# Four PSUM banks for the first 20 attention maxima, and late loads behind the first shift rows

## What was changed

The first 20 maxima of batch 0 take the two maxima banks and the two scores' banks in turn, and each waits for the last maximum that used the same bank, if there is one. The first user of each scores' bank waits for the earlier reader of that bank instead. The first two scores wait for the last of the 20 maxima in their bank. SyncE waits until the first shift rows have landed before it issues the loads of the embedding weights and output biases.

```diff
--- before.py
+++ after.py
@@ -222,8 +222,19 @@
 
 
         M_COUNT = H * TT
+        START_MAXIMA = HG * TT + 4
+
+
         M_BANK = [i % M_BANKS for i in range(M_COUNT - 1)] + [1]
-        M_AGO = [next(a for a in range(1, M_COUNT) if M_BANK[i - a] == M_BANK[i]) for i in range(M_COUNT)]
+        M_START = [(m_ps + s_ps)[i % (M_BANKS + 2)] for i in range(START_MAXIMA)]
+
+        def maximum_bank(b, i):
+            return M_START[i] if b == 0 and i < START_MAXIMA else m_ps[M_BANK[i]]
+
+        def maximum_ago(b, i):
+            same = [a for a in range(1, M_COUNT * b + i + 1) if
+                    maximum_bank((M_COUNT * b + i - a) // M_COUNT, (M_COUNT * b + i - a) % M_COUNT) is maximum_bank(b, i)]
+            return same[0] if same else None
 
         VW = DH + 1
         v_heads = v_aug[:, :, 0:H * VW].rearrange("p t (h d) -> p t h d", d=VW)
@@ -343,8 +354,6 @@
             return ap.rearrange("p (g h d) -> p g d h", g=G, h=HG)
 
         FILM_STEPS = 11
-        START_MAXIMA = HG * TT + 4
-
         def maxima_at(b, k, place):
 
 
@@ -517,6 +526,7 @@
 
             for g in range(3):
                 fill_group(0, g, True)
+            sp.wait_ge(c_in[0], 32)
             for i, w in enumerate((emb_w0, emb_w1)):
                 sp.dma_start(embw[:, i, :, :], w.rearrange("(c p) n -> p c n", p=P)).then_inc(emb_in, 16)
             for i, v in enumerate((out_b0, out_b1)):
@@ -1129,7 +1139,7 @@
 
                     dve.wait_ge(S["c_mm"], at("c_mm", b, g - 1))
                 dve.wait_ge(S["m_mm"], at("m_mm", b, TT * h + t + 1))
-                dve.tensor_reduce(negmax[:, g % 2, TT * j + t:TT * j + t + 1], m_ps[M_BANK[TT * h + t]][:, :], AX.X,
+                dve.tensor_reduce(negmax[:, g % 2, TT * j + t:TT * j + t + 1], maximum_bank(b, TT * h + t)[:, :], AX.X,
                                   ALU.max, negate=True).then_inc(S["m_red"], 1)
 
             def step(b, k, first, last):
@@ -1388,10 +1398,17 @@
                 if t == 0 and j == 0:
                     pe.wait_ge(fill[h // HG], 160 * (b + 1))
                 i = TT * h + t
-                if not (isinstance(b, int) and M_COUNT * b + i < M_AGO[i]):
-
-                    pe.wait_ge(S["m_red"], at("m_red", b, i - M_AGO[i] + 1))
-                pe.matmul(m_ps[M_BANK[TT * h + t]][:, :], qs[g][0:ROWS_SCORE, j, P * t:P * t + P],
+                ago = maximum_ago(b, i)
+                if ago is not None:
+
+                    pe.wait_ge(S["m_red"], at("m_red", b, i - ago + 1))
+                elif maximum_bank(b, i) is s_ps[0]:
+
+                    pe.wait_ge(S["qk_lo"], 2)
+                elif maximum_bank(b, i) is s_ps[1]:
+
+                    pe.wait_ge(bias_set, 5)
+                pe.matmul(maximum_bank(b, i)[:, :], qs[g][0:ROWS_SCORE, j, P * t:P * t + P],
                           ks[g][0:ROWS_SCORE, j, :], start=True, stop=True).then_inc(S["m_mm"], 1)
 
             def scores(b, k, j):
@@ -1400,7 +1417,10 @@
                 g, c = k // TT, k % TT
                 if c == 0 and j == 0:
                     pe.wait_ge(c_in[g % 2], 32 * (2 * b + g // 2 + 1))
-                if not (isinstance(b, int) and 64 * b + HG * k + j < 2):
+                if isinstance(b, int) and 64 * b + HG * k + j < 2:
+
+                    pe.wait_ge(S["m_red"], max(i for i in range(START_MAXIMA) if M_START[i] is s_ps[j]) + 1)
+                else:
 
                     pe.wait_ge(S["exp"], at("exp", b, HG * k + j - 1))
                 pe.matmul(s_ps[j % 2][:, :], ks[g][0:ROWS_SHIFTED, j, P * c:P * c + P],
```

## The program it belongs to

```python
def layer0(x, emb, src_mask, ...):
    xn = layer_norm(x, norm_w, norm_b)
    q = (xn @ q_w + q_b).reshape(Bx, Tx, H, -1)
    k = (xn @ k_w + k_b).reshape(Bx, Tx, H, -1)
    att = jnp.einsum('bnhl,bmhl->bnmh', q, k)
    att = att + (1.0 - mask) * -1000000.0
    att = jax.nn.softmax(att, axis=2)
    v = ((xn @ v_w + v_b) * src_mask[:, :, None]).reshape(Bx, Tx, H, -1)
    y = jnp.einsum('bnmh,bmhl->bnhl', att, v).reshape(Bx, Tx, Dx)
    e = jax.nn.silu(emb) @ emb_w + emb_b
    scale, shift = jnp.split(e[:, None, :], 2, axis=2)
    h = layer_norm(y, sb_norm_w, sb_norm_b) * (1.0 + scale) + shift
    return x + jax.nn.silu(h) @ out_w + out_b
```

## Where the time went without the edit

| | before |
|---|---|
| time, median of 3 runs | 467.38 us (467.08 to 467.57) |
| the profiled execution: its own time | 468.81 us |
| the profiled execution: span | 467.1 us |
| granted TensorE clock, mean | 0.94 of full speed |
| busy: TensorE, VectorE, ScalarE | 90%, 72%, 57% of the span |
| matmuls of the maxima (L1394) | 256, 481 ns each on average |
| reductions of the maxima (L1132) | 256, 685 ns each on average |

### Its profile

The page is one execution under the profiler, slowest core; times in us unless marked ns, Lnnn a source line. Parts: engine busy times, 40 slices in busy tenths (PEclk is TensorE's granted clock), DMA queues, the critical chain, the costliest instruction groups (busy, mean ns, idle before and its releaser), DMA issues.

```text
span 467.1 us, 6615 instructions
## 1 busy us (share of the span) xinstructions
PE 419.2 (90%) x2149; PEld 260.4 (56%) x2149; DVE 337.7 (72%) x784; ACT 267.0 (57%) x496; POOL 100.2 (21%) x215
## 2 busy tenths in 40 slices
PE   7775999999979999969889999699989996889887
PEld 4462455544536666635556676356456662467766
DVE  7766889878777887747868777757877843187574
ACT  4400587646686758565595676575856777520502
POOL 5890220000062600031252400220432002221000
PEclk9966799999999999979989999979999997989997
DMA  5547200412410032112500050203200000120001
GB/s 185 174 146 248 92 4 1 139 49 92 147 58 3 1 97 89 47 47 79 173 3 1 4 180 5 93 2 126 80 1 1 1 3 1 45 69 0 0 2 45
DMA packets 22256, 29.58 MB, mean 63 GB/s; under 512 B 3327, under 2 KB 12362, under 8 KB 22222
## 3 DMA queue, kind: packets, MB, share of 16 engines
q1 hardware_dynamic: 20462, 27.57, 18.2%
q10 hardware_dynamic: 1664, 1.59, 1.1%
q0 software_dynamic: 96, 0.00, 0.0%
HBM read 9.75 MB, written 2.10 MB: 25 GB/s over the span
## 4 chain that ended last, share of the span: by engine, by line
PE 69%; DVE 14%; ACT 6%; issue 4%; DMA 3%; POOL 3%; SPq 0%; ACTq 0%; DVEq 0%
PE w_ps L1226 16%; PE m_ps L1394 13%; PE y_ps L1422 12%; PE s_ps L1406 10%; PE w_ps L1248 5%; DVE negmax L1132 5%; PE y_ps L1210 3%; DVE stats_last L883 2%; PE w_ps L1335 2%; ACT probs L798 1%; ACT zn L770 1%; PE s_ps L1226 1%; PE m_ps L1226 1%; PE w_ps L1346 1%; DMA q_stack<-crow_lo 1%
## 5 line engine op out<-in xcount | busy, mean ns | idle before, releaser
L1132 DVE TENSOR_REDUCE negmax<-m_ps 128x1 f32<-128x512 f32 x256 | 170.4, 685 | 67.3 <-PE m_ps L1394 66.2
L798 ACT ACTIVATE probs<-s_ps 128x512 f32<-128x512 f32 x256 | 147.4, 598 | 100.2 <-PE s_ps L1406 99.1
L1394 PE MATMUL m_ps<-k_stack,q_stack 126*128 126x512 f32 x256 | 121.7, 481 | 12.5 <-DVE negmax L1132 8.7
L1406 PE MATMUL s_ps<-q_stack,k_stack 128*128 128x512 f32 x256 | 105.9, 419 | 5.4 <-DMA q_stack<-crow_lo 2.8
L1394 PEld LDWEIGHTS m_ps<-k_stack,q_stack 126*128 126x128 f32 x256 | 50.9, 200 | 83.2 <-DVE negmax L1132 60.2
L1422 PE MATMUL y_ps<-probs,v_aug 128*32 128x512 f32 x512 | 72.1, 631 | 0.0
L1406 PEld LDWEIGHTS s_ps<-q_stack,k_stack 128*128 128x128 f32 x256 | 50.3, 198 | 17.9 <-ACT probs L798 7.7
L550 POOL TENSOR_TENSOR newton_last<-rstd_last 128x4 f32<-128x4 f32 x27 | 5.3, 198 | 219.6 <-DVE rstd_last L899 218.2
L1248 PE MATMUL w_ps<-ident,zn 128*128 128x128 f32 x88 | 20.3, 339 | 12.8 <-ACT zn L770 9.3
L1248 PEld LDWEIGHTS w_ps<-ident,zn 128*128 128x128 f32 x88 | 12.5, 161 | 21.6 <-issue 10.5
L1210 PE MATMUL y_ps<-ones_two 128*128 128x512 f32 x90 | 23.7, 420 | 0.0
(11 more groups left out here) (256 smaller groups left out, 678.9 us busy)
## 6 DMA issues: line engine op xcount, KB each, us to landing
q_stack<-qk_hi SPq DMA_DIRECT2D x32, 128.0 KB
q_stack<-qk_lo SPq DMA_DIRECT2D x32, 128.0 KB
k_stack<-qk_hi SPq DMA_DIRECT2D x32, 128.0 KB
k_stack<-qk_lo SPq DMA_DIRECT2D x32, 128.0 KB
x_res<-in_x SPq DMA_DIRECT2D x4, 512.0 KB, 3.7
out<-x_res SPq DMA_DIRECT2D x3, 512.0 KB, 2.9
x_in<-in_x ACTq DMA_DIRECT2D x2, 512.0 KB, 3.9
embw<-in_L_cond_emb_w SPq DMA_DIRECT2D x1, 1024.0 KB, 5.8
```

Source lines behind the costliest of these rows:

```text
L798: act.activation(probs[:, k % 2, j, :], s_ps[j % 2][:, :], ACT.Exp).then_inc(S["exp"], 1)
L1132: dve.tensor_reduce(negmax[:, g % 2, TT * j + t:TT * j + t + 1], m_ps[M_BANK[TT * h + t]][:, :], AX.X, ALU.max, negate=True).then_inc(S["m ...
L1394: pe.matmul(m_ps[M_BANK[TT * h + t]][:, :], qs[g][0:ROWS_SCORE, j, P * t:P * t + P], ks[g][0:ROWS_SCORE, j, :], start=True, stop=True).the ...
L1406: pe.matmul(s_ps[j % 2][:, :], ks[g][0:ROWS_SHIFTED, j, P * c:P * c + P], qs[g][0:ROWS_SHIFTED, j, :], start=True, stop=True).then_inc(S[" ...
```

## A guess before measuring

The prediction took a serial start-up, with first scores at 46.19 us waiting for the shift rows, as the bound. 1.3 + 3.5 = 4.8 us, less 0.3 for new waits, gave 4.5 us and 462.9 us, range 461.0 to 465.4.

## Timing with the edit

Change in run time: -1.1%.

The kernel with the change takes 462.02 us (median of 4 runs, 461.38 to 462.6) against 467.48 us before (4 runs, 467.08 to 469.06). The ratio is 0.9887, with a 95% interval of 0.9861 to 0.9913: it is 5.3 us faster, and the interval reaches from 4.1 to 6.5 us. The profiled execution took 461.57 us, with a span of 459.8 us; the one of before took 468.81.

What follows compares the result with a forecast made beforehand.

Steps and rivals of the forecast that it cites:

- Step 1: Early maxima at start-up: four banks instead of two remove 1.3 us of the 2.8 us VectorE waits between maxima.
- The way to a slower kernel: TensorE's clock returns later, 12 us more at half clock cost about 6 us, giving 469 us; chance of slower 0.05.
- Step 2: Shift rows' DMA at start-up: holding back 2 MB of late loads removes about 3.5 us of its 5.4 us.
- The rival: Shift rows' DMA, four banks alone: packets wait behind queued bulk, landing about 45.5 to 46 us; no chance given.
- Step 3: First score: now waits for maximum 18, near 41.4 us, costing at most some tenths; 0.3 us allowed for new waits.
- Step 4: After the first score: nothing gives back the 4.5 us, since TensorE is 90% busy; late loads run beside its work.

## Afterwards

### Why the prediction was right, and where it was too small

**The main cause.** All of the kernel's later work follows from the first score, and the first score waits for 16 maxima, their transpose, and a DMA that writes them back as shift rows. The change shortened this chain in two places: VectorE's idle time among the maxima fell from 2.8 us to none, and the DMA of the shift rows fell from 5.43 to 1.87 us. The first score came 6.73 us earlier (39.46 instead of 46.19 us), and in the traces the later groups kept 6.6 to 6.9 us of it. Each half was run alone: with only the four banks, the loads issued at once, the kernel took 465.53 us (ratio 0.9965), and with only the later loads, issued when the shift rows have landed, and two banks, 464.58 us (ratio 0.9931), where the kernel before took 467.87 beside them and both together have a ratio of 0.9887.

**The forecast as a whole.** 462.9 us was forecast, with a range of 461.0 to 465.4, and 462.02 was measured. The gain was foreseen as 4.5 us and is 5.3 by the ratio. That the two are this close is in part luck: the start-up became 6.73 us shorter, 2.2 us more than was forecast, and the time shows less of it.

**Step 1, the maxima: right in kind, too small.** The forecast took 1.3 of the 2.8 us, since V's products would still hold TensorE, part of the time at its low clock. All of the 2.8 us went, and with a shorter wait for the transpose and a closer sequence of reductions the shift rows were issued 3.2 us earlier. The step overlooked two things. One is the lead that four banks allow: TensorE multiplied five maxima before V's first product, and VectorE had read about two of them when that product began; the others, 0.65 us each, carried it through. The other is that the low clock itself ended earlier: the granted clock from 25 to 32.5 us was 0.77 instead of 0.52, and three of V's four products ran at the upper level instead of two. The early rise is in both traces with four banks (0.77, and 0.73 with the late loads left in place), and in neither of the two with two banks and nothing else to keep TensorE busy (0.52 and 0.50); each is one execution.

The low clock was indeed what starved VectorE with two banks: when products that nobody reads kept the clock at its upper level (granted 1.00) ahead of the maxima, two banks left gaps of 0.7 us instead of 3.1. With only the four banks, 0.4 us of gaps remained, behind V's first product. How much of the 2.8 us the lead took, and how much the earlier rise, stays open: in no run did four banks meet a clock that stayed low. The way to a slower kernel that the forecast named, a clock that comes back later, did not come about.

**Step 2, the DMA: right.** 3.5 us were forecast and 3.56 measured. With only the later loads the same DMA took 1.9 us. With only the four banks, the loads left in place and the shift rows issued at 37.74 us, it took 6.1. So the loads' presence sets its duration. Most of what they add lies ahead of the first packet: it started 4.0 us after the first of the two shift rows was issued in the kernel before, 4.2 us after it with only the four banks, and 1.2 us after it with only the later loads. The rival, that the shift rows stand behind all of the queued bulk, was wrong: with only the four banks they landed at 43.84 us, 2.2 us before the second embedding load did. In the kernel before, the two landed within 0.3 us of each other, so that kernel alone could not tell. The Trainium skill, "DMA: Bandwidth & Descriptors", section "Queues, rings and completion order", says that each DMA engine takes turns between the queues that have work for it, packet by packet; the landing ahead of the bulk agrees with that. What held back the first packet, and why the delay was 4.2 us in one run and 3.5 in the other, is not settled.

**Step 3, the price of the new waits: none seen.** The forecast let 0.3 us go. The first score's new wait is for the nineteenth maximum, which VectorE ended by about 39.0 us (the last two of the 20 begin at 38.31 us and take 1.27 us together); the shift rows landed at 39.41.

**Step 4, that nothing is given back: so in the trace, open in the time.** The late loads ran from 39.4 to 48.8 us, the embedding weights among them to 47.6. The stack of the fourth group was issued from 43.9 us, 6.7 us earlier than before, without a wait of TensorE for it; the second shift rows were issued 6.7 us earlier too. The 6.73 us lie just above the interval of the timed gain (4.1 to 6.5 us), and the profiled run of before, at 468.81 us, was 1.3 us above the median of the four. One trace does not show what the time keeps: with only the four banks the lead of 2.3 us was down to 0.7 us at the last group (376.53 against 377.21 us), in an execution of 468.58 us, the longest of ten. Whether the other executions gain less at the first score, or lose some of it behind, is open.

**The two parts and their sum.** In the traces the first score came 2.3 us earlier with the banks alone, 3.1 us earlier with the later loads alone, and 6.7 us earlier with both, some 1.3 us more than the two added. Each part alone met a limit that the other takes away. With the banks alone, the earlier issue into the same loads landed later after it: 0.7 us of the gain was taken back by the DMA (6.1 instead of 5.4 us). With the later loads alone, the shift rows had landed at 42.5 us, but two banks kept TensorE at the last of the 20 maxima, and the first score started only at 43.1 us, 0.6 us behind the landing.

### What to carry to other kernels

Where a small DMA stands on the path of a serial start-up, look at what bulk is in flight when it is issued: 2 MB of loads whose data is needed much later made an 8 KB write take 5.4 us instead of 1.9, and a wait ahead of the loads cost nothing that the trace shows. Where a producer is slower for a while (here TensorE at its low clock, with other products between), banks that are idle at that time give it the lead that bridges it; size that gain by the lead that it can build ahead of the first long product, and look whether the busier producer also leaves its low clock sooner, as here. When two changes shorten one chain, run each alone and read the start of the work that the chain releases, since each alone may stop at a limit that the other removes.

### What the runs showed of the hardware

The profiled run with only the later loads ended 6.7 us earlier than the one of before (span 460.4 against 467.1 us), although its shift rows were only 3.3 us ahead up to the eighth group (183.10 against 186.41 us) and 5.2 us at the last (372.05 against 377.21 us). The last 1.5 us came behind that, in a stretch in which TensorE's clock differed: these windows of before and then of the run with the later loads cover the same 40 us, and so, but for the 5 us of the lead there, the same work (third column from the right: granted clock).

```profile
380.00:420.00 40.00, 32.58 (x166) 19.35 (x165) 17.31 (x57) 20.11 (x35) 7.49 (x16) 0.87 0.10 34
```

```profile
380.00:420.00 40.00, 32.34 (x167) 20.06 (x168) 19.50 (x66) 17.74 (x31) 7.53 (x16) 0.96 0.10 34
```

For the 1.9 us that the lead grew before the last group the mean clock does not settle the cause: from the eighth to the ninth group it grew by 0.9 us (24.87 us before, 23.97 us with the later loads) at a granted clock of 0.86 in both. So late work whose instructions the edit does not touch took different times in two executions, and at the end it was granted different clocks. The times of the kernel before go with its clock: of 23 executions, from 465.19 to 469.72 us, the four shortest (up to 465.86 us) were granted 0.952 to 0.959 on the mean, and the five longest (from 468.94 us) 0.944 to 0.945. The first score's start in the trace tells a change of the start-up apart more sharply than one time does.

With TensorE nearly idle ahead of the first maximum (1.2 us busy of the 6.1 from 19 to 25.1 us) the granted clock was 0.52 from 25 to 32.5 us in the kernel before, and with ten products that nobody reads ahead of it (3.8 us busy) it was 1.00. The Trainium skill, "TensorE: Matmul & The Clock Gate", section "What's actually happening", says that the array's clock is low by default and that activity releases it; the two starts agree with that.
